# A two-layer gated cross-attention kernel: the first token block's gate is scored inside the last attention units, the second block's inside the expert rounds

## The chip, the cores and the metric

One core of one Trainium2 chip runs the kernel. The metric is the device time of one execution in microseconds (us), taken as the median over runs.

## The reference, cut to what matters

Eight batches of 128 tokens with 256 features (1024 tokens) pass through two layers, each an attention and a mixture of experts. The change touches the seam between the first attention and the first mixture:

```python
x = x + tanh(g_xattn[0]) * L0_xattn(layernorm(x), ctx, ...)   # stage one
x = x + tanh(g_ffn[0]) * L0_ffn(layernorm(x), Wg, W1, W2, W3) # stage two, below
x = x + tanh(g_xattn[1]) * L1_xattn(layernorm(x), ctx, ctx, ...)
x = x + tanh(g_ffn[1]) * L1_ffn(layernorm(x), gate_weight, wi, wo)

# L0_ffn: 8 experts, hidden 176 each, top 2
scores = einsum('btd,ed->bte', x, Wg)
topk_s, topk_i = top_k(scores, 2)
probs = softmax(topk_s)
w = einsum('btk,btke->bte', probs, onehot(topk_i))
for e in range(8):
    h = silu(x @ W1[e].T) * (x @ W2[e].T)
    y = y + w[..., e:e+1] * (h @ W3[e].T)
```

## The kernel before, in words

The program is written engine by engine; the order on each engine is the order of the code, and semaphores hold the engines together. Names of sync, gpsimd, scalar, vector and tensor engine are SP, POOL, ACT, DVE and PE.

**Stage one** has 64 units (8 batches of 8 head groups). `schedule` calls each engine's `step(n, live)` for n = 0 to 72; unit u is at another phase in each step: its projection at n = u, head statistics at u+1, head norms and transposes at u+2, scores at u+3, exponentials at u+4 (`exponentials`, L575), the probabilities' transposes at u+5, values at u+6, rounding to fp8 at u+7 and u+8, and the output projection (`output`, L1296) at u+9, for two units at a time. So steps 64 to 72 only drain. When a batch's eight units are through, DVE adds them to X (L993) and raises `res_done`; the eighth add ends the stage.

**The gate of stage two** needs, for each 128-token tile, the layer norm of X (`tile_stats` L898, `part_rstd` on POOL L468, `tile_norms` L904), PE transposes into PSUM (L1324), an ACT copy in full (`NT`) and one rounded to the matmul's format (`NTH`, L628), the rest `NTL` on DVE (`tokens_low`, L913), scores by PE against WG (`gate_scores`, L1306), the best two and the weights on DVE (`best` L1013, then L1037 to L1055), an exponential on ACT (L688), PE transposes of the weights (L1409), a DVE copy to WTE (L1072), a DMA to DRAM (`wrow`, L385), and DMAs that spread each expert's row over partitions (WT, L391). `TOKENS_AT` = 65 and `EARLY` = 7: tiles 0 to 6 get statistics, norms, transposes and some scores in the drain; tile 7 and all that follows the scores comes after the eighth add, for all 1024 tokens at once.

**Stage two** is 22 rounds v: two blocks (`blk`) of 512 tokens, each with 11 slices j of 128 of the 1408 hidden columns. In a round PE runs `inputs` (L1370: 12 matmuls of 512 columns, two rounds ahead, two PSUM banks alternating) and `mixed` (L1384: 12 matmul pairs of 256 columns, that is 12 instructions). Between them lie ACT's silu (L696), DVE's product `times_silu` (L1062), DVE's product with WT (L1097), ACT's rounded copy HHH (L711) and DVE's rest HHL (L1103). `inputs(v+2)` waits until `times_silu(v)` has freed its bank. W12 and W3 are split into a high part by ACT (L634, L637) and a low part by POOL (L513, L516).

**SP** issues the loads in order: after the eighth add WQ1, CTX and four expert loads of 1 MB (L379 to L382), then `wrow`, then WT for four rounds ahead (`WT_BUFS`), and after round 4's WT 32 DMAs that clear ein and eres (L398, L399).

Of the kernel before, what the change touches and what calls it, by code (L numbers as in the profile page):

```python
# [4 lines left out]
F32 = mybir.dt.float32  # L5
# [40 lines left out]
def flamingo(nc, x_in, ctxT_in, params_in, wqkv_in, wkvx_in, wproj_in, ident_in, w12_in, w3_in, wg_in,  # L46
             table_in, ctx_in, wqkv1_in, gw_in, wiwo_in, out):
    es = ExitStack()
    with es:
# [157 lines left out]
        CTX = place("CTX", [P, NB, DM], F32, at=ctx_at)  # L207
        at = work_at
# [58 lines left out]
        names = """ident_in_s w12_in_s w3_in_s wg_in_s table_in_s ctx1_in_s wqkv1_in_s gw_in_s w12h w12l n_T  # L267
# [46 lines left out]
        TOKENS_AT = UNITS + 1  # L314
# [13 lines left out]
        EARLY = NB - 1  # L328
        PARTS = [range(EARLY), range(EARLY, NB), range(TPB), range(TPB, NB)] + [range(b, b + 1) for b in range(NB)]
# [17 lines left out]
        def _(sp):  # L347
# [15 lines left out]
            def expert_weights(e):  # L363
                sp.dma_start(WI[e][:, :, :], wiwo_in[e, :, 0:KD * I1].rearrange("p (k i) -> p k i", k=KD))\
                    .then_inc(wiwo_in_s[e], 16)
                sp.dma_start(WO[e][:, :, :], wiwo_in[e, :, KD * I1:].rearrange("p (c o) -> p c o", c=NI))\
                    .then_inc(wiwo_in_s[e], 16)

# [9 lines left out]
            sp.wait_ge(res_done, NB)  # L378
            sp.dma_start(WQ1[:, :, :], wqkv1_in).then_inc(Z["wqkv1_in_s"], 16)  # L379
            sp.dma_start(CTX[:, :, :], ctx_in.rearrange("b p d -> p b d")).then_inc(Z["ctx1_in_s"], 16)  # L380
            expert_weights(1)
            expert_weights(2)  # L382

            sp.wait_ge(Z["w_te"], 1)
            sp.dma_start(wrow, WTE[:, :]).then_inc(Z["w_row"], 16)  # L385
            sp.wait_ge(Z["w_row"], 16)
            for v in range(NBLK * NJ):
                blk, j = divmod(v, NJ)
                wait(sp, Z["hh_raw"], v - WT_BUFS + 1)
                for e, p0, p1 in row_segments(j):  # L390
                    sp.dma_start(WT[p0:p1, v % WT_BUFS], wrow[e:e + 1, TB * blk:TB * blk + TB].broadcast_to([p1 - p0, TB]))\  # L391
                        .then_inc(wt_in[v % WT_BUFS], 16)
                if v == 4:
                    sp.wait_ge(Z["zeroed"], 1)
                    for e in range(E1):
                        for h in range(2):
                            at = CAP * e + HALF * h
                            sp.dma_start(ein[at:at + HALF], zeros[0:HALF, :]).then_inc(ein_zero, 16)  # L398
                            sp.dma_start(eres[at:at + HALF], zeros[0:HALF, 0:DM]).then_inc(ein_zero, 16)  # L399
                if v == NJ + 1:  # L400
                    sp.wait_ge(Z["w12h"], NJ)
                    sp.wait_ge(Z["w12l"], NJ)
                    expert_weights(3)
# [21 lines left out]
        def _(pool):  # L425
# [48 lines left out]

            def batch_scale(c, t):
# [12 lines left out]
            def step(n, live):  # L488
# [14 lines left out]
                if n == TOKENS_AT:  # L503
# [3 lines left out]

            part_rstd(1)

            for j in range(NJ):  # L510
                c = slice(P * j, P * j + P)
                pool.wait_ge(Z["w12h"], j + 1)
                nc.gpsimd.tensor_tensor(W12L[:, :, :, c], W12[:, :, :, c], W12H[:, :, :, c].bitcast(F32), ALU.subtract)\  # L513
                    .then_inc(Z["w12l"], 1)
                pool.wait_ge(Z["w3h"], j + 1)
                nc.gpsimd.tensor_tensor(W3L[:, j], W3[:, j], W3H[:, j].bitcast(F32), ALU.subtract)\  # L516
                    .then_inc(Z["w3l"], 1)
# [29 lines left out]
        def _(act):  # L547
# [74 lines left out]
            def tokens_transposed(u, dst, done):  # L622


                act.wait_ge(Z["n_T"], u + 1)
                for t0, t1 in ((0, TPB), (TPB, EARLY)) if u == 0 else ((EARLY, NB),):
                    src = PS[:, t0 // TPB:t0 // TPB + 3:2, P * (t0 % TPB):P * (t0 % TPB + t1 - t0)]
                    last = nc.scalar.activation(dst[:, :, P * t0:P * t1], src, ACT.Identity)  # L628
                last.then_inc(done, 1)
# [6 lines left out]
            def split_w3_high(j):  # L636
                nc.scalar.activation(W3H[:, j], W3[:, j], ACT.Identity).then_inc(Z["w3h"], 1)  # L637

# [9 lines left out]
            def step(n, live):  # L648
# [22 lines left out]
                if n == TOKENS_AT + 2:  # L671
                    tokens_transposed(0, NT, Z["nt_raw"])
# [4 lines left out]
            tokens_transposed(0, NTH, Z["nt_hi"])  # L677
            act.wait_ge(Z["w12_in_s"], 16 * KD)
            act.wait_ge(Z["w3_in_s"], 16)
            for j in range(4):  # L680
                split_w12_high(j)
                if j == 0:
                    act.wait_ge(F_done, UNITS)
                split_w3_high(j)
            tokens_transposed(1, NT, Z["nt_raw"])
            tokens_transposed(1, NTH, Z["nt_hi"])
            act.wait_ge(Z["gap_done"], 1)
            nc.scalar.activation(r8[:, 1], r8[:, 0], ACT.Exp).then_inc(Z["gap_exp"], 1)  # L688
# [935 lines left out]
```

## Time and profile before

| | us |
|---|---|
| median of 3 runs (lowest, highest) | 677.55 (677.05, 680.07) |
| the profiled execution: its time | 676.02 |
| the profiled execution: its span | 674.2 |
| PE, DVE, ACT, POOL busy in the span | 590.0, 493.6, 466.1, 385.4 |
| mean granted TensorE clock | 0.958 |

The span runs from the first to the last instruction; the time has 1.8 us more around it. Times in rows count from the span's start. On a timeline row an entry gives start, duration, engine, line, operation, output<-inputs, shapes and count; the bracket is the idle time before it with what ended it. In this trace one matmul instruction of f32 with moving data of 128x8 or 128x128 in L1279 or L1310 shows as two records, and one of the transposes (L1271, L1324) as one. The granted clock is 1.0 at 2.4 GHz and 0.50 at 1.2 GHz.

### The profile page before, as it was taken

To read this page: it belongs to the slowest core of one execution; us is meant where nothing else is said; L and a number is where in the kernel's file an instruction comes from. 1 tells how busy PE (TensorE), PEld (TensorE's weight loads), DVE (VectorE), ACT (ScalarE), POOL (GpSimd) and SP (SyncE) were. 2 spreads that over 40 slices of the span, in tenths; PEclk is the share of its full clock that TensorE was granted. 3 is DMA by queue.
4 is the path that set the end of the run, shared out by engine and by line. 5 is a ranking of instruction groups with operands and counts; after the bars stand their busy time and mean duration, and the time that the engine had idled before them with its cause. 6 is when DMAs were issued, how large, how long until landed. Compare 5 with 4: busy or idle time off the path is not lost.

```text
span 674.2 us, 13433 instructions
## 1 busy us (share of the span) xinstructions
PE 590.0 (88%) x4083; PEld 537.2 (80%) x4083; DVE 493.6 (73%) x1486; ACT 466.1 (69%) x1450; POOL 385.4 (57%) x758
## 2 busy tenths in 40 slices
PE   0778999999999999999999965889999885199995
PEld 0667889999999989999999855677888675199995
DVE  5999999999999999999999995654474676200111
ACT  5789999999999999999999974432232562122221
POOL 2589988888888878878777724900010144712222
PEclk9989999999999999999999997879999997599998
DMA  8842000000000000000004204565520670491000
GB/s 295 334 79 48 1 0 3 1 2 1 2 1 2 1 1 1 2 1 2 0 3 172 97 7 148 201 181 148 180 77 19 250 280 33 133 246 43 17 18 16
DMA packets 20855, 51.45 MB, mean 76 GB/s; under 512 B 3086, under 2 KB 11866, under 8 KB 18352
## 3 DMA queue, kind: packets, MB, share of 16 engines
q1 hardware_dynamic: 18672, 45.34, 19.5%
q0 software_dynamic: 2112, 5.25, 3.3%
q8 instruction: 34, 0.56, 0.3%
q14 instruction: 37, 0.30, 0.1%
HBM read 45.81 MB, written 7.13 MB: 79 GB/s over the span
## 4 chain that ended last, share of the span: by engine, by line
PE 40%; DVE 29%; POOL 16%; issue 7%; SPq 3%; DMA 2%; ACT 2%; POOLq 0%; DVEq 0%; ACTq 0%
PE PS L1516 6%; PE PS L1379 5%; DVE heads L873 5%; PE PS L1527 5%; DVE st L866 5%; POOL sm L452 5%; PE PS L1252 4%; PE PS L1390 3%; PE PS L1255 3%; PE PS L1279 3%; DVE nmax L860 2%; PE PS L1293 2%; PE PS L1271 2%; DVE prob L879 2%; PE PS L1302 2%
## 5 line engine op out<-in xcount | busy, mean ns | idle before, releaser
L452 POOL TENSOR_TENSOR sm<-sm,consts 128x6 f32<-128x6 f32 (+3 forms) x76 | 120.2, 1582 | 6.0
L440 POOL TENSOR_TENSOR sm<-st 128x6 f32<-128x6 f32 (+3 forms) x76 | 19.1, 251 | 169.1 <-DVE st L1089 89.2
L1252 PE MATMUL PS<-WL,XQ 128*128 128x256 f32 x384 | 100.8, 298 | 11.1 <-DVE WL L851 8.8
L579 ACT ACTIVATE prob<-PS,nmax 128x128 f32<-128x128 f32 x256 | 96.7, 472 | 7.0 <-DVE nmax L860 6.7
L1252 PE MATMUL PS<-WH,XQ 128*128 128x256 f32 x384 | 95.5, 284 | 0.0
L873 DVE TENSOR_SCALAR heads<-heads,sm 128x128 f32<-128x128 f32 x320 | 89.7, 349 | 1.2 <-POOL sm L452 1.0
L1252 PEld LDWEIGHTS PS<-WL,XQ 128*128 128x128 f32 x384 | 73.8, 192 | 12.7 <-issue 9.2
L866 DVE BATCH_NORM_STATS2 st<-heads 128x6 f32<-128x128 f32 x384 | 80.2, 277 | 3.3 <-ACT heads L567 2.0
L613 ACT ACTIVATE CAT<-PS,rsm 128x128 bf16<-128x128 f32 x256 | 79.1, 474 | 3.4 <-PE PS L1293 3.0
L1252 PEld LDWEIGHTS PS<-WH,XQ 128*128 128x128 f32 x384 | 74.1, 193 | 0.0
L579 ACT ACTIVATION_READ_ACCUMULATOR prob<-PS,nmax 128x1 f32 x256 | 73.9, 312 | 0.0
L1279 PE MATMUL PS<-KT,QT 128*128 128x128 f32 x512 | 68.5, 277 | 3.7 <-ACT prob L579 3.7
L587 ACT ACTIVATE QT<-PS,qaff 128x256 f32<-128x256 f32 x128 | 69.9, 639 | 1.7 <-PE PS L1271 1.5
L1223 DVE SCALAR_TENSOR_TENSOR FO<-PS,DIN,DX 80x256 f32<-80x256 f32 x16 | 7.0, 476 | 83.6 <-PE PS L1536 83.6
L1293 PE MATMUL PS<-PT,V 128*128 128x256 f32 x256 | 66.1, 381 | 1.6 <-ACT PT L620 1.6
L1279 PEld LDWEIGHTS PS<-KT,QT 128*128 128x128 f32 x512 | 62.8, 193 | 4.5 <-issue 4.5
L1255 PE MATMUL PS<-WX,CTXT 128*128 128x256 f32 x256 | 65.9, 380 | 0.0
L460 POOL TENSOR_SCALAR heads<-heads,sm 128x128 f32<-128x128 f32 x64 | 58.4, 912 | 6.9
L1271 PE MATMUL PS<-ident,heads 128*128 128x128 f32 x384 | 53.7, 277 | 6.0 <-DVE heads L873 5.8
L595 ACT ACTIVATE KT<-PS,prm 128x128 f32<-128x128 f32 x128 | 57.1, 547 | 0.0
L1271 PEld LDWEIGHTS PS<-ident,heads 128*128 128x128 f32 x384 | 45.4, 142 | 14.7 <-DVE heads L873 10.0
L540 POOL DMA_INDIRECT out<-FO,DIN x16 | 14.6, 912 | 63.2 <-DVE FO L1223 60.8
(189 smaller groups left out, 1552.3 us busy)
## 6 DMA issues: line engine op xcount, KB each, us to landing
WI<-wiwo SPq DMA_DIRECT2D x8, 1024.0 KB, 8.5
WO<-wiwo SPq DMA_DIRECT2D x8, 1024.0 KB, 10.4
wraw<-wqkv SPq DMA_DIRECT2D x7, 768.0 KB, 9.9
W<-w SPq DMA_DIRECT2D x3, 1408.0 KB, 8.3
WX<-wkvx SPq DMA_DIRECT2D x8, 256.0 KB, 10.5
WP<-wproj POOLq DMA_DIRECT2D x4, 512.0 KB, 5.3
WT<-wrow SPq DMA_DIRECT2D x8, 256.0 KB, 3.2
ein<-zeros SPq DMA_DIRECT2D x16, 80.6 KB, 2.0
```

The costliest lines, as they stand in the source:

```text
L452: tt(rows(8, 1), rows(9, 1), const(0, 1), ALU.pow).then_inc(hrstd, 1)
L460: nc.gpsimd.tensor_scalar(head(u, 5), head(u, 5), sm[:, r, MEAN, 5:6], sm[:, r, RSTD, 5:6], ALU.subtract, ALU.mult).then_inc(norm5_done, 1)
L579: last = nc.scalar.activation(prob[:, g % 2, j], pS[:, j], ACT.Exp, bias=nmax[:, g % 2, j:j + 1], accum_out=psum_[:, g % 2, j:j + 1])
L587: last = nc.scalar.activation(QT[:, g % 2, 2 * j:2 * j + 2].rearrange("p j s -> p (j s)"), pTq[:, 256 * j:256 * j + 256], ACT.Identity, sc ...
L613: last = nc.scalar.activation(CAT[:, q % 3, u % 2, j], pO[:, j], ACT.Identity, scale=rsm[:, 4 * g + j:4 * g + j + 1])
L866: last = nc.vector.bn_stats(st[:, g % 2, i], head(u, i))
L873: last = nc.vector.tensor_scalar(head(u, i), head(u, i), sm[:, g % 2, MEAN, i:i + 1], sm[:, g % 2, RSTD, i:i + 1], ALU.subtract, ALU.mult)
L1252: mm(pP[:, at // 512, at % 512:at % 512 + 256], XQ[:, b % 2, t, k], W[:, g, k, at:at + 256], start=(k == 0 and W is WL), stop=(k == KD - 1 ...
L1255: last = mm(pP[:, 1, 256:512], CTXT[:, b, k], WX[:, g, k], start=(k == 0), stop=(k == KD - 1))
L1271: last = nc.tensor.transpose(dst, head(u, i), ident[:, :])
L1279: last = mm(pS[:, j], QT[:, g % 2, j], KT[:, g % 2, j // 2], start=True, stop=True)
L1293: last = mm(pO[:, 2 * j:2 * j + 2], V[:, g // 2, j, g % 2], PT[:, g % 2, 2 * j:2 * j + 2], start=True, stop=True)
```

## The change

Block one (tiles 0 to 3, 512 tokens) and block two (tiles 4 to 7) are now handled apart.

- Block one: `tile_stats` of one tile at each of steps 57 to 60, `part_rstd(0)` on POOL at step 61, `tile_norms(0)` at step 63 (into N0, over the first half of CTXT), PE transposes at 64, NT at 65, NTH at 66, scores at the end of PE's step 66; at step 67 DVE's `tokens_low`, `best(0)`, `mixture_hot(0)`, at 68 `mixture_weights(0)`, at 69 PE's transposes of the weights and `inputs(0)`, at 70 `inputs(1)`. WTE's copy stands at step 69 and `times_silu(0)` at 71 on DVE.
- ACT splits W12's slices 0 to 5 at steps 66 to 70, later ones in rounds 0 to 4 (`W12_AHEAD` = 6), W3's in rounds (`W3_AHEAD` = 3). DVE takes the low parts of slices 0 to 2 (`DVE_LOWS`) in steps 67 to 69.
- Block two: norms on DVE in round 1, transposes, NT and NTH of one k each in rounds 2 and 3, `tokens_low` in 3 and 4, scores in 4, `best` in 5, the exponential and `mixture_hot` in 6, weights in 7, transposes and WTE in 8.
- SP: wrow is written in two halves; the WQ1 and CTX loads come after round 4's WT, the four expert loads one each after those of rounds 5 to 8, the 32 clearing DMAs after 9 and 10 (16 each).

```diff
-        TOKENS_AT = UNITS + 1
+        SIDE = (3, 4)
+        W12_AT = {UNITS + 2: (0,), UNITS + 3: (1,), UNITS + 4: (2,), UNITS + 5: (3,), UNITS + 6: (4, 5)}
+        W12_AHEAD, W3_AHEAD, DVE_LOWS = 6, 3, 3
...
-        PARTS = [range(EARLY), range(EARLY, NB), range(TPB), range(TPB, NB)] + [range(b, b + 1) for b in range(NB)]
+        PARTS = [range(TPB), range(TPB, NB), range(TPB), range(TPB, NB)] + [range(b, b + 1) for b in range(NB)]
...
-            sp.dma_start(wrow, WTE[:, :]).then_inc(Z["w_row"], 16)
...
+                if j == 0:
...
+                    sp.wait_ge(Z["w_te"], blk + 1)
+                    sp.dma_start(wrow[:, cols], WTE[:, cols]).then_inc(Z["w_row"], 16)
+                    sp.wait_ge(Z["w_row"], 16 * blk + 16)
...
+                if v in (5, 6):
+                    up_weights(v - 4)
+                if v in (7, 8):
+                    down_weights(v - 6)
...
+                if v in (9, 10):
...
+                        buf, n = (ein, ROW) if v == 9 else (eres, DM)
+                        sp.dma_start(buf[a:a + HALF], zeros[0:HALF, 0:n]).then_inc(ein_zero, 16)
...
+            split_w12_low(DVE_LOWS)
+            pool.wait_ge(res_done, NB)
+            split_w3_low(0)
             part_rstd(1)
+            for j in range(1, NJ):
+                if j > DVE_LOWS:
+                    split_w12_low(j)
+                split_w3_low(j)
...
+                if n == UNITS + 1:
+                    tokens_transposed(NT, Z["nt_raw"])
+                if n == UNITS + 2:
+                    tokens_transposed(NTH, Z["nt_hi"])
+                    act.wait_ge(Z["w12_in_s"], 16 * KD)
+                if n == UNITS + 4:
+                    gap_exponential(0)
+                for j in W12_AT.get(n, ()):
+                    split_w12_high(j)
...
+                if v + W12_AHEAD < NJ:
+                    split_w12_high(v + W12_AHEAD)
+                if v + W3_AHEAD < NJ:
+                    split_w3_high(v + W3_AHEAD)
+                if v in (2, 3):
+                    tokens_transposed_late(v - 2)
+                if v == 6:
+                    gap_exponential(1)
...
+                i = n - (UNITS - 3 - TPB)
+                if i in PARTS[0]:
+                    dve.wait_ge(res_done, i + 1)
+                    tile_stats(0, i)
+                if n == UNITS - 1:
+                    tile_norms(0)
+                if n == UNITS + 3:
+                    tokens_low((slice(None), slice(None), slice(0, TB)), 1, 1)
+                    best(0)
+                    mixture_hot(0)
+                    split_w12_first(0)
+                if n == UNITS + 4:
+                    split_w12_first(1)
+                    mixture_weights(0)
+                if n == UNITS + 5:
+                    split_w12_first(2)
+                    for i in PARTS[1][:-1]:
...
+                        tile_stats(1, i)
+                    dve.wait_ge(O_done, UNITS)
+                    weights_transposed(0, SIDE[1])
+                if n == UNITS + 7:
+                    times_silu(0)
...
             dve.wait_ge(res_done, NB)
...
+            tile_stats(1, NB - 1)
+            times_silu(1)
             nc.vector.tensor_copy(tri[:, :], tcol["tri"])
...
+                if v == 1:
+                    tile_norms(1)
+                if v in (3, 4):
+                    tokens_low((slice(None), v - 3, slice(TB, 2 * TB)), v - 1, v - 1)
+                if v == 5:
+                    best(1)
+                if v == 6:
+                    mixture_hot(1)
+                if v == 7:
+                    mixture_weights(1)
+                if v == 8:
+                    weights_transposed(1, SIDE[1])
...
+                if n == UNITS:
+                    transpose_tokens()
+                if n == UNITS + 2:
+                    gates_of(0)
+                if n == UNITS + 5:
...
+                    transpose_weights(0, SIDE[1])
+                    inputs(0, 0, 0)
+                if n == UNITS + 6:
+                    inputs(1, 0, 1)
...
+                if v in (2, 3):
+                    transpose_tokens_late(v - 2)
+                if v == 4:
+                    gates_of(1)
+                if v == 8:
+                    transpose_weights(1, SIDE[1])
```

PE, the drain from step 66 to step 69 (WG are the gate's weights, w the mixture's weights, N and N0 the normed tokens). Before:

```order
L1279 MATMUL PS<-KT,QT 128x128 x4
L1293 MATMUL PS<-PT,V 128x256 x2
L1286 MATMUL PS<-ident,prob 128x128 x4
L1324 MATMUL PS<-ident,N 128x128 x14
L1293 MATMUL PS<-PT,V 128x256 x2
L1286 MATMUL PS<-ident,prob 128x128 x4
L1302 MATMUL PS<-WP,CAT 128x256 x8
L1293 MATMUL PS<-PT,V 128x256 x2
L1302 MATMUL PS<-WP,CAT 128x256 x8
L1310 MATMUL PS<-WG,NT 128x8 x4
```

and now:

```order
L1343 MATMUL PS<-KT,QT 128x128 x4
L1377 MATMUL PS<-WG,NT 128x8 x8
L1357 MATMUL PS<-PT,V 128x256 x2
L1350 MATMUL PS<-ident,prob 128x128 x4
L1357 MATMUL PS<-PT,V 128x256 x2
L1350 MATMUL PS<-ident,prob 128x128 x4
L1366 MATMUL PS<-WP,CAT 128x256 x8
L1357 MATMUL PS<-PT,V 128x256 x2
L1415 MATMUL PS<-ident,w_118 8x128 x4
L1434 MATMUL PS<-NTH,W12L 128x512
```

The scores of block one stand ahead of the values of unit 61, and the weights' transposes and `inputs(0)` stand ahead of the output projection of units 60 and 61.

DVE, from step 67's reciprocal to the weights' copy, now:

```order
L912 TENSOR_TENSOR prob<-prob,rinv 128x512
L950 TENSOR_TENSOR NTL<-NT,NTH 128x2x512
L968 COPY sc_111<-PS 128x32
L972 MAX mx_113<-sc_111 128x8 x4
...
L849 TENSOR_SCALAR CAT<-CAT 128x1024
...
L1016 TENSOR_TENSOR W12L<-W_86,W12H 128x4x128
...
L1004 TENSOR_TENSOR oh_117<-oh_117,r_116 128x32 x2
...
L863 TENSOR_TENSOR CAT<-CAT,cm 128x1024
...
L1016 TENSOR_TENSOR W12L<-W_86,W12H 128x4x128
L933 BN_STATS st_55<-X 128x6 x3
L1011 COPY WTE<-PS 8x512
L849 TENSOR_SCALAR CAT<-CAT 128x1024
```

Before, the probabilities' product of step 67 (L879) was followed at once by the roundings of CAT (L816 to L896, three times); now the gate's work lies between them.

ACT, rounds 2 and 6 (sA is the silu, L654 the rounded tokens), now:

```order
L736 ACTIVATE HHH<-tB 128x512
L664 ACTIVATE W12H<-W_86 128x4x128
L667 ACTIVATE W3H<-W_89 128x256
L653 ACTIVATE NT<-PS 128x512
L654 ACTIVATE NTH<-PS 128x512
L673 ACTIVATE sA<-PS 128x512
...
L736 ACTIVATE HHH<-tB 128x512
L667 ACTIVATE W3H<-W_89 128x256
L659 ACT_TABLE_LOAD
L659 ACTIVATE r_116<-r_116 128x4
L673 ACT_TABLE_LOAD
L673 ACTIVATE sA<-PS 128x512
```

Before, a round on ACT held only the silu and HHH; now five of the first rounds hold two splits, and rounds 2, 3 and 6 also work for block two.

## Rows read from the trace of the kernel before

**Rows 1.** The page: granted clock in 40 slices of 16.9 us, in tenths.

```profile
PEclk9989999999999999999999997879999997599998
```

**Rows 2.** The chain of waits, eighth add to round 0 (start us, us, what).

```profile
412.38 0.49 DVE X L993
...
421.90 0.66 DVE mx L1020 x8
...
428.62 0.66 DVE w L1055
...
433.36 1.79 DMA wrow<-WTE
435.16 3.99 DMA WT<-wrow
439.27 0.70 DVE tB L1097
```

**Rows 3.** The chain of waits: clearing DMAs, late WT, `mixed` 5, `inputs` 7, `mixed` 8.

```profile
444.21 0.45 SPq L399
...
458.10 2.80 DMA WT<-wrow
...
463.26 1.70 PE PS L1390 x12
464.96 2.75 PE PS L1379 x12
...
476.07 1.43 PE PS L1390 x12
```

**Rows 4.** Timeline of PE: scores of unit 63, token transposes, gate scores, `mixed` 0.

```profile
396.56 1.13 PE L1279 MATMUL PS<-KT,QT 128*128 128x128 f32 x8 [2.27 <-ACT prob L579]
...
400.31 1.72 PE L1324 MATMUL PS<-ident,N 128*128 128x128 f32 x14 [1.31 <-DVE N L908]
...
407.87 0.96 PE L1310 MATMUL PS<-WG,NT 128*128 128x8 f32 x8
...
441.40 0.58 PE L1390 MATMUL PS<-W3L,HHH 128*128 128x256 f32 x1 [4.01 <-DVE HHL L1103]
```

**Rows 5.** Timeline of DVE, steps 64 to 66 and the gate's work after.

```profile
382.13 1.45 DVE L866 BATCH_NORM_STATS2 st<-heads 128x6 f32<-128x128 f32 x6 [0.22 <-ACT V L572]
...
391.85 2.38 DVE L900 BATCH_NORM_STATS2 st<-X 128x6 f32<-128x256 f32 x7
...
397.81 2.35 DVE L908 TENSOR_SCALAR N<-X,sm 128x256 f32<-128x256 f32 x7 [0.46 <-POOL sm L452]
...
413.24 2.01 DVE L918 TENSOR_TENSOR NTL<-NT,NTH 128x1792 fp32r<-128x1792 f32 x1
...
426.62 1.97 DVE L1052 TENSOR_TENSOR oh<-oh,r 128x64 f32<-128x64 f32 x2
...
432.06 1.27 DVE L1072 COPY WTE<-PS 8x512 f32<-8x512 f32 x2
...
446.82 0.69 DVE L1097 TENSOR_TENSOR tB<-tB,WT 128x512 f32<-128x512 f32 x1
```

**Rows 6.** Timeline of ACT: token copies, a split, the table load, the silu behind it.

```profile
408.27 1.74 ACT L628 ACTIVATE NTH<-PS 128x1024 fp32r<-128x1024 f32 x2
...
425.40 0.61 ACT L634 ACTIVATE W12H<-W 128x512 fp32r<-128x512 f32 x1
...
426.35 1.28 ACT L696 ACT_TABLE_LOAD   x1
427.64 0.60 ACT L696 ACTIVATE sA<-PS 128x512 f32<-128x512 f32 x1
```

**Rows 7.** Timeline of POOL: the last low split of W12.

```profile
436.88 1.29 POOL L513 TENSOR_TENSOR W12L<-W,W12H 128x512 fp32r<-128x512 f32 x1
```

**Rows 8.** Window: length, busy PE, PEld, DVE, ACT, POOL, clock, DMA share, GB/s.

```profile
441.40:446.50 5.10, 5.10 (x24) 5.10 (x25) 3.54 (x6) 2.23 (x4) 0.00 (x0) 0.50 0.67 204
```

**Rows 9.** The page, DMA issues: count, KB each, median us to landing.

```profile
WT<-wrow SPq DMA_DIRECT2D x8, 256.0 KB, 3.2
```

More of the change, by code:

```diff
@@ new lines, in _, with step_of, after, best @@
+            counts, total = {}, [0]
+            def step_of(name):
+                total[0] += 1
+                counts[name] = total[0]
+                return routing, 1
+            def after(name):
+                return routing, counts[name]
+            bc = lambda ap, shape: ap.unsqueeze(2).broadcast_to(shape)
+            def best(blk):
+                t0, t1 = TPB * blk, TPB * blk + TPB
+                dve.wait_ge(Z["scores_done"], blk + 1)
+                nc.vector.tensor_copy(sc8[:, t0:t1], PS[:, SIDE[blk], 8 * t0:8 * t1].rearrange("p (i e) -> p i e", e=8))\
+                    .then_inc(*step_of(f"sc{blk}"))
+                dve.wait_ge(*after(f"sc{blk}"))
+                for i in range(t0, t1):
+                    last = nc.vector.max(mx8[:, i], sc8[:, i])
+                last.then_inc(*step_of(f"two{blk}"))
+                dve.wait_ge(*after(f"two{blk}"))
+                tt(r8[:, 0, t0:t1], mx8[:, t0:t1, 1], mx8[:, t0:t1, 0], ALU.subtract).then_inc(Z["gap_done"], 1)
+                for i in range(t0, t1):
+                    last = nc.vector.max_index(ix8[:, i], mx8[:, i], sc8[:, i])
+                last.then_inc(*step_of(f"ix{blk}"))
+                dve.wait_ge(*after(f"ix{blk}"))
+                nc.vector.tensor_copy(ixf[:, t0:t1], ix8[:, t0:t1, 0:2]).then_inc(*step_of(f"ixf{blk}"))
@@ L1030, in _ @@
-            dve.wait_ge(res_done, NB)
-            tile_stats(1, EARLY)
-            tokens_low(0)
-            tile_norms(1)
-            tokens_low(1)
-            best()
-            tt(r8[:, 0], mx8[:, :, 1], mx8[:, :, 0], ALU.subtract).then_inc(Z["gap_done"], 1)
-            dve.wait_ge(Z["table_in_s"], 16)
-            dve.wait_ge(*after("ixf_done"))
-            for c in range(2):
-                last = tt(oh8[:, c], over_tiles(tcol["iota_e"]), bc(ixf[:, :, c], [P, NB, 8]), ALU.is_equal)
@@ L1067, in _ @@
             nc.vector.memset(zeros[:, ROW - 1:ROW], 1.0).then_inc(Z["zeroed"], 1)
-            times_silu(0)
-            times_silu(1)
-            dve.wait_ge(Z["w_T"], 1)
-            for h in range(2):
-                last = nc.vector.tensor_copy(WTE[:, TB * h:TB * h + TB], PS[0:E0, 5 + h])
-            last.then_inc(Z["w_te"], 1)
             dve.wait_ge(gate_done, 1)
@@ new lines, in transpose_weights, with inputs @@
+            def transpose_weights(blk, bank):
+                pe.wait_ge(Z["w_done"], blk + 1)
+                for i in PARTS[blk]:
+                    last = nc.tensor.transpose(PS[0:E0, bank, P * (i % TPB):P * (i % TPB) + P], w8[:, i], ident[:, :])
+                last.then_inc(Z["w_T"], 1)
+            def inputs(v, blk, j):
+                if j < DVE_LOWS:
+                    pe.wait_ge(Z["w12l_first"], j + 1)
+                else:
+                    pe.wait_ge(Z["w12l"], j - DVE_LOWS + 1)
+                pe.wait_ge(Z["nt_hi"], 1 + KD * blk)
+                pe.wait_ge(Z["nt_lo"], 1 + KD * blk)
+                if v == 1:
+                    pe.wait_ge(Z["gap_done"], 1)
+                if v >= 2:
+                    pe.wait_ge(Z["tb_done"], v - 1)
+                for which in range(2):
+                    n = 0
+                    for k in range(KD):
+                        for W, NN in ((W12L, NTH), (W12H, NTL), (W12H, NTH)):
+                            last = mm(PS[:, 2 * which + v % 2], W[:, k, which, P * j:P * j + P],
+                                      NN[:, k, TB * blk:TB * blk + TB], start=(n == 0), stop=(n == 5))
+                            n += 1
+                last.then_inc(Z["ab_done"], 1)
```

286 lines of the change are left out of this document (125 added, 161 removed).

## The prediction

> **What bounds the kernel now.** The page comes first. Its clock row [rows 1] is at 9 and above in attention, and falls to 7, 8 and 7 in the three slices from 405 to 455 us: there the kernel is neither in attention nor in full expert rounds. The chain of waits says what fills that gap. The eighth add stands at 412.38, and then nothing but one serial string follows: last tile's norm, scores, top two, weights, their way through DRAM (1.79 and 3.99), and the product with WT at 439.27 [rows 2]. PE's timeline shows the price: the first `mixed` starts at 441.40 [rows 4], 29.0 us after the add. The four `inputs` that PE can do meanwhile are done with room to spare. From there PE sets the pace: a round is 1.43 + 2.75 = 4.18 us, with `mixed` 8 starting at 476.07 and ending at 477.5 [rows 3]. So I measure two distances: to the start of `mixed` 0 (441.4), and from there to the end of `mixed` 8 (36.1 us), behind which the two programs do the same.
>
> **Part one, the drain: the eighth add comes later.** In the drain ACT, DVE and PE hand units to each other and any of the three can be the late one.
> Off the string: seven statistics (2.38) and seven norms (2.35), both between exponentials that wait for them [rows 5]: 4.7 us.
> On it: four statistics at steps 57 to 60, 0.34 each by the same row, 1.4 together, against DVE pauses of 0.22 us or more a step [rows 5]; I take 0.7 (0 to 1.4). Four norms at step 63, 1.3. Both copies (1.0 each, from 1.74 for 1792 columns) and a W12 split (0.6) on ACT [rows 6], 2.6, and the gate scores on PE in front of unit 61's values: 8 matmuls are 16 records, and 8 records took 0.96 [rows 4], so 1.9. ACT's and PE's parts overlap for about one, I take 3.5 of the 4.5. POOL's norm at step 61 falls into its pauses, since the heads it prepares are used a step later; at nothing, at most the 1.0 of one lost pause.
> Then DVE in steps 67 to 69, all ahead of the last rounding of CAT: NTL 1.2 (2.01 for 1792 columns), best two and one-hot 2.0, weights 1.5, three low splits 2.1 (0.69 each, as the product of 512 columns), three statistics 1.0, WTE 0.6 [rows 5]: 8.4. The two estimates for the small operations (3.5) are half of the eight-tile chain before, which took 7.4 us from the first maximum to the end of the weights' sum [rows 2]. After that `times_silu(0)` 0.7.
> Sum: 0.7 + 1.3 + 3.5 + 8.4 + 0.7 − 4.7 = 9.9. The eighth add starts at about 422.3 instead of 412.4.
>
> **What then lies before `mixed` 0.** WTE is written near 417, wrow and WT take 1.8 and 3.2 [rows 2, 9] with no megabyte in front of them, so WT is there by 422.3. From the add's start: add 0.5, one statistic 0.4, `times_silu(1)` 0.7, the constants about 1.3, WT product 0.7, HHH 0.6, HHL 0.7 and handovers 0.6, 5.5 in all: 427.8. PE needs the same: two `inputs` of 2.75 behind the last output projection (it ended just before the add). Hence `mixed` 0 at 427.8, if PE runs at full clock, 13.6 earlier.
> It will not quite. Before, the clock stood at 1.0 while PE paused 2.27 us [rows 4, 1], and was at 0.50 after the pause of 4 us in front of `mixed` 0, and for its first 5.1 us, in which 24 records took 5.10 instead of 2.86 [rows 4, 8]. Now PE has about 4 us with nothing between unit 63's values, which end near 409.8 (2.7 later than before: 0.8 by the terms so far, and 1.9 in which ACT waits for the gate's gap, behind NTL and the maxima, before it scales unit 62 and 63), and the weights, ready near 413.6, since best two, one-hot and weights are worked out on DVE meanwhile. I let `inputs(0)` run at 1.2 GHz: 2.75 becomes 5.1 to 5.5, everything behind it 2.6 later. `mixed` 0 at 430.4: **11.0 us gained**; between 8 and 13.6.
>
> **Part two, rounds 0 to 8.** Nine `mixed` and seven `inputs` at full clock are 32.1 [rows 3], so 4.0 of the 36.1 are loss: 2.2 by the half clock (5.10 instead of 2.86 [rows 8]), which I have put into part one, and most of the rest by the late WT of round 5, which landed at 460.9 with `mixed` 5 waiting until 463.26, because SP had 32 clearing DMAs at 0.45 each in front of it [rows 3]. Now 16 stand behind WT 9 and 16 behind WT 10, 7.4 us each; WT runs up to four rounds (16.7 us) ahead, so 14.8 us are covered. Left: 32.4, with 0.3 for handovers.
> Added on PE: 8 token transposes, 1.0 (14 took 1.72 [rows 4]); gate scores 1.9 [rows 4]; four weight transposes 0.5: 3.4.
> Added waits: in rounds 2 and 3 ACT stands with NT and NTH behind PE's transposes, and the next silu behind ACT. From the transposes' end: two copies 1.2, silu 0.6, `times_silu` 0.7 [rows 5, 6], handovers 0.1, against `mixed`'s 1.43 on PE: 1.2 each time. In round 8 DVE waits for the weights' transposes and copies WTE (0.6) before `times_silu(9)`: 0.1. Sum 2.4.
> POOL's splits now run beside rounds 0 to 7 (before it was done at 438.2, in front of round 0 [rows 7]). DVE's products read two SBUF tiles like POOL's split; with POOL busy, two products of 64 columns took 1.97 [rows 5], far above what their size asks. At nothing if they miss each other, 1.29 [rows 7] in each of the four tight rounds otherwise: 0 to 5.2. I take 1.0, near the low end, because POOL works half of a round and only a wait on the tight rounds shows. The Trainium skill (SBUF — State Buffer, "SBUF: two separate sides") says this pair of ports is an exclusive lock, held for the whole instruction; by that rule alone, met every time, the upper end would hold and the forecast would be 4 us later.
> The Exp in round 6 needs two table loads. The row: 1.28, and the silu 1.29 behind its start [rows 6]. A split (0.4), two loads and the Exp put silu 7 some 3.2 us behind HHH(6); `times_silu(7)` is due 5.6 us after `inputs(7)` (`mixed` 5, `inputs` 8, `mixed` 6), and by the walk through the rounds it comes 4.9 after it: nothing. The Trainium skill (ScalarE: Activation LUTs, "What ACT_TABLE_LOAD costs") gives 2.66 a switch with the drain and advises against switching sets; by that the silu would be 2.7 later and the sum 2 worse, but the row shows no drain.
> Expert loads of 1 MB now stand between WT loads (3.2 to landing [rows 9]), one a round, against four rounds of lead: nothing. The second half of wrow (1.8 + 3.2) follows WTE in round 8 and ends about when the product of round 11 wants it; `mixed` 11 stands 5 us later: nothing.
> Rounds 0 to 8: 32.4 + 3.4 + 2.4 + 1.0 = 39.2, **3.1 us lost**.
>
> **The sum.** 11.0 − 3.1 = 7.9 us. The profiled execution took 676.02 (span 674.2), so it would be 668.1; the median of the three runs shown is 1.5 above it, 677.55, and against that the forecast is **669.6 us**. About 0.5% (3.4 us) is what a measurement of this kernel can tell from no change.
>
> **The rivals.**
> A, the clock holds: the pause in the drain stays short, as 2.27 did, and POOL and DVE miss each other. 2.6 + 1.0 more: 666.0. For it: I have been careful with small operations. Against: PE has little work from 400 on. Chance 0.17.
> B, the expected gain goes back into the drain: the gate's small steps cost nearly as much for four tiles as for eight (7 instead of 3.5 us, if most of it is fixed cost), the statistics cost their full 1.4, and the rounds' waits double to 4.8. That is 3.5 + 0.7 + 2.4 = 6.6 less, a gain of 1.3: 676.2. For it: the drain is serial, each handover counts. Against: small operations of before were slowed by POOL. Chance 0.13.
> C, slower: PE's clock does not recover. Pauses of 1.2 in rounds 1, 2 and 3, behind a half-clock drain, keep TensorE at 1.2 GHz; a round is then about 7.9 instead of 4.18, 3.7 more, though the 2.4 of waits vanish in it. Rounds 0 to 4 so: 18.5 − 2.4 = 16.1 − 7.9: 8.2 slower, 685.8. It decides from (7.9 + 3.4 + 2.4) / 3.7, nearly four slow rounds. For it: before, PE needed 5 us of steady work to get its clock back [rows 8]. Against: in that stretch it did, with the same matmuls, and 2.27 of pause did not cost it. Chance 0.08.
>
> **How the numbers follow.** Forecast 0.62, A 0.17, B 0.13, C 0.08. The range: gains from 13.6 (A, with the statistics hidden and few waits) to 2.0 (most of B) give 664.0 to 675.5, leaving out C and the far half of B. Faster by over 0.5%: forecast, A and a little of B, less the forecast's worst end, 0.81; within 0.5%: 0.11; slower: 0.08.
>
> **What would show it.** The eighth add at 421 to 426 us (right), its wait before it DVE's CAT rounding; `mixed` 0 at 428 to 432; the clock at 0.50 for some 5 us between 413 and 422 and 1.0 from round 0 on; PE pauses of about 1.2 us behind `mixed` 2 and 3 ended by `times_silu`; no wait for WT anywhere; `mixed` 8 ending near 469.6 in that trace. Wrong, if the add is beyond 429, if a clock of 0.50 stands in rounds 2 to 8, if DVE's products of 512 columns often take over 1 us there, or if WT ends a wait.

## The result, and the profile after

The changed kernel takes 671.72 us in the median of 4 runs (670.67 to 672.63), the kernel before 678.27 on the same chip (677.05 to 680.07, 4 runs): a ratio of 0.991 with a 95% interval of 0.988 to 0.993, so 6.5 us faster. The forecast was 669.6, within 664.0 to 675.5. Run again in a later set beside 11 runs of before, it took 671.89 us, ratio 0.9915 (0.9897 to 0.9932). The profiled execution took 672.63 us (span 670.7, before 674.2): its gain of 3.4 us is smaller than the medians' 6.5, and the working below explains the 3.4.

First the page's clock row, to be held against [rows 1]:

```profile
PEclk9989999999999999999999988989999997599998
```

The three slices from 402 to 453 us now read 8, 9 and 8 instead of 7, 8 and 7, and the one ahead of them (386 to 402), which read 9, reads 8. The windows show where 0.50 still is (length, busy PE, PEld, DVE, ACT, POOL with counts, clock, DMA share, GB/s):

```profile
398.00:404.00 6.00, 6.00 (x29) 5.53 (x29) 2.51 (x4) 1.51 (x3) 0.00 (x0) 0.55 0.00 0
...
410.00:414.00 4.00, 1.13 (x4) 0.68 (x4) 3.72 (x12) 3.31 (x9) 0.87 (x1) 1.00 0.00 0
414.00:420.00 6.00, 4.89 (x17) 3.71 (x18) 5.79 (x15) 1.59 (x4) 0.39 (x1) 0.72 0.02 5
420.00:430.00 10.00, 10.00 (x54) 8.19 (x53) 5.73 (x13) 4.31 (x10) 4.45 (x10) 1.00 0.49 127
430.00:436.00 6.00, 2.97 (x26) 2.79 (x24) 5.92 (x7) 1.32 (x4) 5.09 (x5) 1.00 1.05 313
436.00:440.00 4.00, 4.00 (x11) 3.15 (x12) 1.25 (x2) 1.45 (x3) 1.81 (x2) 0.57 0.86 292
440.00:470.00 30.00, 27.34 (x164) 23.82 (x163) 19.37 (x42) 14.13 (x26) 10.55 (x10) 1.00 0.67 207
```

There are three such stretches: around 400, around 417, and 436 to 440, which is already in the rounds. PE's timeline answers to [rows 4] (L1377 gate scores, L1357 values, L1415 weight transposes, L1434 `inputs`, L1479 `mixed`; single rows of longer groups):

```profile
397.74 1.22 PE L1343 MATMUL PS<-KT,QT 128*128 128x128 f32 x8 [2.13 <-ACT prob L602]
398.75 3.43 PE L1377 MATMUL PS<-WG,NT 128*128 128x8 f32 x16
402.03 2.05 PE L1357 MATMUL PS<-PT,V 128*128 128x256 f32 x4
...
415.11 0.60 PE L1415 MATMUL PS<-ident,w 128*8 128x128 f32 x4 [3.82 <-DVE w L1007]
...
429.90 0.28 PE L1479 MATMUL PS<-W3L,HHH 128*128 128x256 f32 x1
...
435.98 0.58 PE L1434 MATMUL PS<-NTH,W12L 128*128 128x512 f32 x1 [3.03 <-DVE tB L1023]
```

`mixed` 0 starts at 429.90 (forecast 430.4), 11.5 us earlier than before. The third stretch follows a pause of 3.03 us ahead of `inputs(4)`. PE's waits over rounds 0 to 8 (for whom, us, times, longest):

```profile
PE PS L1434 <- DVE tB L1023: 5.7, 4, 3.0
```

and the end of that piece in the chain of waits, to be held against [rows 3]:

```profile
460.22 1.28 ACT L659
...
461.73 1.28 ACT L673
...
463.03 0.61 ACT sA L673
463.63 0.02 issue
463.66 0.70 DVE tB L1023
464.36 0.14 issue
464.49 2.99 PE PS L1434 x12
...
472.36 1.43 PE PS L1479 x12
```

`mixed` 8 ends at 473.79 where it ended at 477.5, and the 3.7 us reach the end of the program nearly whole: the last round of block two ends at 524.43 instead of 527.86, and the span is 3.5 shorter. So all of the difference lies in the two distances of the prediction. Rounds 0 to 8 took 43.9 us, 7.8 more than before, where 3.1 more were forecast. What stands in front of `inputs(4)` is on DVE and POOL:

```profile
429.38 0.63 ACT L736 ACTIVATE HHH<-tB 128x512 fp32r<-128x512 f32 x1 [0.53 <-DVE tB L1149]
430.05 1.15 DVE L1155 TENSOR_TENSOR HHL<-tB,HHH 128x512 fp32r<-128x512 f32 x1 [0.70 <-ACT HHH L736]
431.12 4.12 DVE L941 TENSOR_SCALAR N<-X,sm 128x256 f32<-128x256 f32 x4
435.16 0.68 DVE L1023 TENSOR_TENSOR tB<-sA,PS 128x512 f32<-128x512 f32 x1
```

```profile
428.77 3.02 POOL L497 TENSOR_TENSOR W3L<-W,W3H 128x256 fp32r<-128x256 f32 x3
431.75 1.34 POOL L492 TENSOR_TENSOR W12L<-W,W12H 128x512 fp32r<-128x512 f32 x1
433.05 0.77 POOL L497 TENSOR_TENSOR W3L<-W,W3H 128x256 fp32r<-128x256 f32 x1
433.78 1.31 POOL L492 TENSOR_TENSOR W12L<-W,W12H 128x512 fp32r<-128x512 f32 x1
```

Four norms of 128x256 take 4.12 us, the same kind that took 2.35 for seven before [rows 5]. Record by record they are 0.82, 1.38, 0.81 and 1.35 us long and end at 431.94, 433.24, 433.97 and 435.24. POOL is busy without a gap through all of it, and its splits end at 431.79, 433.09, 433.82 and 435.09: the two engines take turns, and each norm ends 0.15 us behind one split. Just before, the W3L splits took 1.0 each, where the one at 425.18 took 0.75. Only after the norms can DVE do `times_silu(2)`, for which `inputs(4)` waits.

### The profile page after: what moved, and what is told of

It is laid out like the page before. It is cut to its first block, busy times and chain, and to the rows that moved or that the text cites. A ratio compares the mean times of both kernels' runs of the same rounds, so it can differ in the third digit from the quotient of the medians.

```text
span 670.7 us, 13481 instructions
## 1 busy us (share of the span) xinstructions
PE 589.7 (88%) x4083; PEld 536.6 (80%) x4083; DVE 499.0 (74%) x1501; ACT 468.8 (70%) x1454; POOL 384.4 (57%) x755
## 4 chain that ended last, share of the span: by engine, by line
PE 46%; DVE 27%; POOL 14%; issue 7%; ACT 3%; DMA 1%; POOLq 0%; DVEq 0%; SPq 0%; ACTq 0%
PE PS L1434 7%; PE PS L1603 6%; PE PS L1316 6%; PE PS L1614 5%; DVE heads L906 4%; DVE st L899 4%; POOL sm L466 4%; PE PS L1343 3%; PE PS L1319 3%; PE PS L1479 3%; PE PS L1357 3%; PE PS L1335 2%; PE PS L1366 2%; DVE nmax L893 2%; PE PS L1350 2%
## 5 line engine op out<-in xcount | busy, mean ns | idle before, releaser
L466 POOL TENSOR_TENSOR sm<-sm,consts 128x6 f32<-128x6 f32 (+2 forms) x76 | 119.8, 1576 | 6.0
L454 POOL TENSOR_TENSOR sm<-st 128x6 f32<-128x6 f32 (+2 forms) x76 | 17.3, 228 | 112.6 <-DVE st L1141 57.5
L1357 PE MATMUL PS<-PT,V 128*128 128x256 f32 x256 | 67.1, 385 | 2.8 <-ACT PT L643 2.8
## 6 DMA issues: line engine op xcount, KB each, us to landing
WX<-wkvx SPq DMA_DIRECT2D x8, 256.0 KB, 10.3
```

The lines of the kernel that those rows point to most:

```text
L466: tt(rows(8, 1), rows(9, 1), const(0, 1), ALU.pow).then_inc(hrstd, 1)
L1357: last = mm(pO[:, 2 * j:2 * j + 2], V[:, g // 2, j, g % 2], PT[:, g % 2, 2 * j:2 * j + 2], start=True, stop=True)
```

## The experiments

Each ratio is against before on the same chip. Experiments 1 to 4 ran in one set (before 679.04 us, 11 runs); 5 to 7 and the changed kernel again ran in another, on another chip (before 678.12, 11 runs). The first row is from the result above. So the medians of 1 to 4 have no changed kernel beside them: with the medians as they are, 1, 2 and 3 gain 2.8, 2.6 and 2.4 us on it, by the ratios 3.6, 3.7 and 3.2.

Two distances are read in each trace: the start of `mixed` 0, and from there to the end of `mixed` 8. A third column is needed, because the traces differ already before anything that the experiments edit: PE's scores of unit 63 start anywhere from 397.74 to 400.71 us. It gives the distance from these scores to `mixed` 0, the drain alone.

| kernel | median us | ratio (95%) | `mixed` 0 | scores of unit 63, from there to `mixed` 0 | `inputs(4)` waits, takes | rounds 0 to 8 |
|---|---|---|---|---|---|---|
| before | | | 441.40 | 396.56, 44.8 | | 36.1 |
| changed | 671.72 | 0.991 (0.988 to 0.993) | 429.90 | 397.74, 32.2 | 3.03, 4.58 | 43.9 |
| changed, again | 671.89 | 0.9915 (0.9897 to 0.9932) | 428.43 | 398.70, 29.7 | 3.04, 4.44 | 43.8 |
| 1 POOL clear of the norms | 668.96 | 0.9854 (0.9835 to 0.9873) | 431.19 | 400.71, 30.5 | 0.29, 3.02 | 39.6 |
| 2 silu first | 669.09 | 0.9852 (0.9834 to 0.9869) | 427.97 | 397.96, 30.0 | 3.05, 5.46 | 41.8 |
| 3 gates later | 669.32 | 0.986 (0.984 to 0.988) | 426.53 | 398.13, 28.4 | 3.05, 4.57 | 43.9 |
| 4 loads together | 688.76 | 1.0154 (1.0131 to 1.0176) | 445.42 | 398.64, 46.8 | 0.43, 3.00 | 42.5 |
| 5 POOL later too | 667.74 | 0.9861 (0.9833 to 0.989) | 428.99 | 399.38, 29.6 | 0.47, 2.99 | 40.5 |
| 6 three together | 661.56 | 0.9769 (0.9745 to 0.9792) | 424.82 | 399.38, 25.4 | 0.48, 2.97 | 37.5 |
| 7 three and a swap | 660.89 | 0.9756 (0.9738 to 0.9774) | 423.05 | 398.21, 24.8 | 0.47, 2.98 | 38.1 |

**1. POOL kept clear of the norms.**

```diff
+            for j in range(DVE_LOWS, DVE_LOWS + 3):
+                split_w12_low(j)
             pool.wait_ge(res_done, NB)
             split_w3_low(0)
             part_rstd(1)
+            split_w3_low(1)
+            split_w3_low(2)
+            pool.wait_ge(ln_done, NB)
```

> Edit: on POOL the low splits W12L(4) and W12L(5) are issued before the wait for the eighth add, and the splits from round 3's on wait until the four norms of block two are done. Nothing is computed otherwise. Theory P (POOL and DVE get in each other's way): the four norms on DVE in round 1, 4.12 us beside the splits, come back to about 1.4, the low split of the gated product before them from 1.15 to 0.69; the pause of PE before inputs(4), 3.03 us, shrinks to under 0.3, and the granted clock stays at 1.0 in rounds 2 and 3, so that inputs(4) takes 2.8 to 3.0 instead of 4.58. Gain 3.1 + 1.7 = 4.8 against the changed kernel: 666.9 us. Rival Q (the norms are slow for another reason, X or N's place or the wait for the statistics): norms stay near 4, time 671 to 672. Rival R (the pause goes, the clock falls anyway): 668.6.

Measured 668.96 us. The norms, and the window over rounds 2 and 3:

```profile
431.35 1.15 DVE L1159 TENSOR_TENSOR HHL<-tB,HHH 128x512 fp32r<-128x512 f32 x1 [0.70 <-ACT HHH L740]
432.42 1.37 DVE L945 TENSOR_SCALAR N<-X,sm 128x256 f32<-128x256 f32 x4
...
433.71 0.68 DVE L1027 TENSOR_TENSOR tB<-sA,PS 128x512 f32<-128x512 f32 x1
```

```profile
432.00:440.00 8.00, 7.12 (x47) 6.17 (x45) 4.18 (x9) 3.66 (x8) 3.86 (x4) 1.00 1.05 331
```

4.12 became 1.37, the pause 0.29, and the clock is 1.0 where it was 0.57. Rounds 0 to 8 take 39.6 us, 4.3 less than the changed kernel. Theory P holds; Q is out (same data and same wait for the statistics, another duration), and so is R. One part of the expectation was missed: the low split ahead of the norms stayed at 1.15 instead of 0.69, for two W3L splits (430.07 to 431.95) still ran beside it. The 4.3 are therefore what the norms cost, and not all that POOL costs.

That less than the 4.8 arrived (2.8 by the medians, 3.6 by the ratios) lies ahead of round 0. In this trace the scores of unit 63 started only at 400.71, behind a stretch at 0.50 from 389 to 392 that no other trace has, and that stands ahead of everything the edit touches:

```profile
400.71 1.13 PE L1347 MATMUL PS<-KT,QT 128*128 128x128 f32 x8 [2.14 <-ACT prob L606]
```

The drain from there took 30.5 us, between the 32.2 and the 29.7 of the changed kernel. One cost in it is the edit's own: three splits ran on POOL beside DVE's rounding and low split (1.66 and 1.78 us instead of 0.69), and PE waited for the last rounding:

```profile
424.83 1.05 PE L1370 MATMUL PS<-WP,CAT 128*128 128x256 bf16 x8 [1.19 <-DVE CAT L933]
```

**2. The silu ahead of the token copies.** On ACT `silu(v + 1)` stands in front of `tokens_transposed_late(v - 2)` in rounds 2 and 3, and is left out at the start of rounds 3 and 4.

```diff
                 if v in (2, 3):
+                    silu(v + 1)
                     tokens_transposed_late(v - 2)
```

> Edit: in rounds 2 and 3 ACT does the silu of the next round before the two copies of the transposed tokens of block two instead of behind them. Theory: the pauses of PE of 1.05 us each before inputs(5) and inputs(6), which times_silu(3) and (4) end, fall away: 2.1 us less than the changed kernel, 669.6 us. Rival: the copies are then late themselves, and what waits for them (the low split of the tokens, the second half of the transposes) pushes the products of rounds 3 and 4 back by the same: 671.7 us, with the pauses at another instruction.

Measured 669.09 us. PE's waits in rounds 0 to 8 were 5.7 us, four times; now a single one is left:

```profile
PE PS L1436 <- DVE tB L1025: 3.0, 1, 3.0
```

The two pauses of 1.05 are gone and nothing took their place. The third, 0.6 us behind the two table loads of round 6, went too, most likely because PE comes there later after a slower `inputs(4)`: in experiments 6 and 7, where `inputs(4)` runs at full clock, a wait of 0.28 and 0.25 is left there. Rounds take 41.8 us, 2.1 less, though `inputs(4)` ran at 0.50 for its whole length and took 5.46.

**3. The gate scores a step later.**

```diff
-                if n == UNITS + 2:
+                if n == UNITS + 3:
                     gates_of(0)
```

> Edit: the 16 gate score products of block one are moved one step later on PE, from in front of the values of unit 62 to behind its transposed probabilities. Theory G (they stand in the way of the last exponentials): the values start at 398.7 instead of 402.0 and take 1.0 instead of 2.05, ACT's four CAT copies and the last exponentials behind them come 4.3 us earlier, and so does all that follows on the way to the weights: 667.4 us. Rival H (the clock falls at the same time after the same pause of PE, whatever is queued there): the other work runs at 0.50 instead, the gain is the 1.9 of the scores at full clock or less: 669.8 us. Rival I (scores, their copy and the best two become the late ones, for DVE waits for the scores): within 0.5 of 671.7.

Measured 669.32 us. Theory G's mechanism is right, but the size is nearer to H's. The scores, in a window at 0.55, had stood between unit 63's scores and the values, ACT's CAT copies wait for the values, and the last exponentials stand behind the copies. Now:

```profile
404.68 1.44 PE L1357 MATMUL PS<-PT,V 128*128 128x256 f32 x4 [0.77 <-ACT PT L643]
411.73 0.60 PE L1415 MATMUL PS<-ident,w 128*8 128x128 f32 x4 [2.08 <-DVE w L1007]
```

The weight transposes start at 411.73 instead of 415.11, `mixed` 0 3.4 us earlier than in the first trace of the changed kernel and 1.9 earlier than in the second. Counted from the scores of unit 63 the drain is 28.4 us: 3.8 less than in the first trace, but only 1.2 to 2.1 less than in the four others that have the gate scores in the old place (29.6 to 30.5). The clock fell here too (0.82 in 396 to 400, 0.76 in 400 to 404), so the work in the scores' place ran slowly. It need not: in experiments 6 and 7, with the same order on PE, it stood at 1.00 from 398 to 402 and fell only at 403.5 to 404.5. Whether the order changes the clock is open. Rounds 0 to 8 take 43.9 us, just as long: this cost is the drain's alone.

**4. The loads in one piece again.** Six loads, 5.2 MB (five of 1024 KB, one of 192), are issued ahead of the weights' store, behind the eighth add, and taken out of rounds 4 to 8.

> Edit: only the part of the change that spreads the loads is undone: the two loads of the next stage and the four one megabyte loads of experts 1 and 2 are issued together ahead of the round trip of the weights, behind the eighth add, as before the change. Theory: the store of the weights leaves after 424.6 plus six issues (about 3 us) instead of at 418.6, and behind 4.5 MB on the same queue; at 350 to 440 GB/s of the rows of before that is 10 to 13 us of transfer, so the first raw product goes from 426.7 to between 436 and 441 and the kernel is slower than the changed one by 9 to 14 us: 681 to 686 us, slower than the kernel before. Rival (the weights' transfers are not held up by the loads): only the 9 us that the store leaves later counts less 2 us of slack, 676 to 679 us.

Measured 688.76 us, more than the 681 to 686 forecast for it. The chain shows the store itself behind the loads, where it took 1.79 before [rows 2], and PE's pause. The store landed at 439.25, as the expectation has it, but WT's 3.91 still follow it, and the expectation had no room for them:

```profile
426.88 12.35 DMA wrow<-WTE
439.25 3.91 DMA WT<-wrow
```

```profile
445.42 0.58 PE L1474 MATMUL PS<-W3L,HHH 128*128 128x256 f32 x1 [16.92 <-DVE HHL L1150]
```

So the spread is what lets the rest of the change pay: without it, early weights wait for their transfer, and the kernel is 9.7 us slower than before the change. Two things are in this: the store is issued at 426.88 instead of 418.6, 8.3 us later, and it then takes some 10 us longer.

**5. The splits later as well.** As 1, with `pool.wait_ge(cat_done, UNITS // 2)` ahead of the three W12 splits.

> Edit: as in the first experiment (POOL's low splits kept away from the four norms of round 1), and all three low splits W12L(3) to (5) wait on POOL until the last rounding of the attention output is done, so that they fall into DVE's pause before the eighth add. Theory: rounds 0 to 8 take 39.6 us as in the first experiment, and what that one lost in the drain (weights transposed 1.5 us later, the output projection waiting 1.19 us for the rounding) is not lost; the product 0.97 us on DVE in the weights' chain comes back to 0.16. Gain against the changed kernel 4.3 + 0.8 = 5.1: 666.6 us. Rival: the drain's place is the clock's doing and not the splits': 668.4 as the first experiment. Second rival: the splits are now late for inputs(3), with a pause of PE there of 1 or more, 668 or more.

Measured 667.74 us where 666.6 was expected; its ratio is not told apart from the first experiment's. `mixed` 0 came 2.2 us sooner (428.99), of which 0.9 lies in the drain (29.6 instead of 30.5), and the rest ahead of it. But rounds took 40.5 instead of 39.6, because W3L(1) now came late for `mixed` 1. What is won on one side of POOL's queue is partly paid on the other:

```profile
431.06 0.35 PE L1484 MATMUL PS<-W3L,HHH 128*128 128x256 f32 x1 [0.48 <-POOL W3L L497]
```

**The changed kernel again.**

> No edit: the changed kernel once more, beside the others of this set, as their yardstick and to see how much of a profiled run's drain is the run's own. Expected 671.7 us within 1; if the clock of the drain differs from run to run, the stretch at 0.50 behind the last scores of stage one is not the 6 us of the first profile, and the start of round 0 moves by 1 to 2 us with it, while rounds 0 to 8 take 43.9 us again within 0.5 or up to 1 more where inputs(4) runs at 0.50 to its end.

671.89 us; rounds 43.8. The drain's clock does differ between executions of one program. Here one stretch of 0.50 reaches from about 400 to 414 and `inputs(0)` runs at full clock (2.98 us); in the first trace there were two, and `inputs(0)` took 4.59. `mixed` 0 moved by 1.5 us with it, and by 2.4 if counted from the scores of unit 63, which started 1.0 later here:

```profile
402.00:414.00 12.00, 9.67 (x32) 7.07 (x31) 6.34 (x28) 5.79 (x21) 0.00 (x0) 0.51 0.00 0
414.00:434.00 20.00, 16.39 (x92) 13.49 (x92) 17.78 (x33) 9.71 (x21) 10.86 (x15) 1.00 0.53 148
```

Differences of up to 1.5 us at the start of `mixed` 0, or of up to 2.4 in the drain, are therefore not evidence by themselves; the rounds' length repeats to 0.1.

**6. Experiments 5, 2 and 3 together.**

> Edit: the last one, with the silu of rounds 3 and 4 ahead of the token copies on ACT, and the gate scores of block one a step later on PE. Theory (three separate causes, each on the path): the gains add: rounds 0 to 8 take 39.6 - 2.1 = 37.5 us, with no pause of PE over 0.3, and round 0 starts 3.4 + 0.8 us earlier; 43.9 - 37.5 + 4.2 = 10.6 off the changed kernel: 661.1 us. Rival (one bound hides behind another, transfers of WT or the splits of POOL): less than 8 of it, 663.7 or more, with a pause of PE that names it.

Measured 661.56 us, against 661.1 forecast. PE's waits in rounds 0 to 8 are all in two lines; the two of 0.5 are longer than the 0.3 that was expected at most:

```profile
PE PS L1441 <- DVE tB L1030: 0.8, 2, 0.5
PE PS L1486 <- POOL W3L L497: 0.5, 1, 0.5
```

Rounds take 37.5 us, as worked out, 6.4 less than the 43.9: the gains of experiments 1 and 2 (4.3 and 2.1) add. The match hides two differences of nearly the same size. Experiment 5, which stands under this one, has 40.5 and not 39.6; and the order on ACT is worth 3.0 here instead of 2.1, since `inputs(4)` runs at full clock with and without it.

The drain is less clear. Against experiment 5, whose scores of unit 63 start at the same 399.38, it is 4.2 us shorter (25.4 instead of 29.6), where experiment 3 alone gave 1.2 to 2.1. The clock had a part in this: its stretch at 0.50 is about 3.4 us long here and some 13 in experiment 5, and it starts late:

```profile
399.38 1.13 PE L1350 MATMUL PS<-KT,QT 128*128 128x128 f32 x8 [2.14 <-ACT prob L607]
...
404.56 2.08 PE L1364 MATMUL PS<-PT,V 128*128 128x256 f32 x4 [1.06 <-ACT PT L648]
```

How much of the 4.2 is the edit's and how much the clock's is not shown. The time is 10.3 us below the changed kernel and 16.6 below the one before, both in the same set.

**7. And `inputs(0)` ahead of the weights' transposes.**

```diff
-                    transpose_weights(0, SIDE[1])
                     inputs(0, 0, 0)
+                    transpose_weights(0, SIDE[1])
```

> Edit: the same three, and on PE the products of inputs(0) stand ahead of the transposes of the weights of block one, for which PE waits 2 to 3.8 us in every profile so far, and which inputs(0) does not need. Theory: inputs(0) begins 2.1 us or more earlier, the transposes fall behind it without a wait, and the weights' round trip through memory, 3 us long with 2 us to spare, is 0.9 us later and stays hidden: 2 us less than the three, 659.1 us. Rival: the rounding of the attention output or the round trip becomes the last to end, and the time is that of the three, 661.1, or up to 1 more.

Measured 660.89 us where 659.1 was expected; the intervals overlap with 6, so a further gain is not shown by the times. In the trace `inputs(0)` starts at 408.02 instead of 411.95, but `mixed` 0 only 1.8 earlier, and 1.2 of that stands already at the scores of unit 63. The swap took 0.6 us from the drain, and the rounds are 0.6 longer (38.1), so the trace has no gain of its own. The rival is right, for the rounding of the attention output ends last, and then POOL's split:

```profile
416.54 1.05 PE L1373 MATMUL PS<-WP,CAT 128*128 128x256 bf16 x8 [1.07 <-DVE CAT L936]
...
425.71 0.36 PE L1486 MATMUL PS<-W3L,HHH 128*128 128x256 f32 x1 [0.99 <-POOL W3L L497]
```

## Why the prediction was right, and which terms were not

The mechanism was right: the gate's string ahead of round 0 gets shorter by some 11 us, and the rounds pay part of it back. The size of the second part was not, and that the time still lies well inside the range is partly luck. For the profiled execution the working gives 668.1, and it took 672.63. For the medians the miss is only 2.1 us, since the profiled execution of before, 676.02, lies below all 26 other runs of before (lowest 676.19), and 2.25 below the median of 678.27. Where it was faster, no run shows. Two of the prediction's own signs of being wrong came: a clock of 0.50 in round 2, and DVE operations of 512 columns over 1 us in the rounds (1.15, 1.23, 1.70).

**Part one, 11.0 forecast, 11.5 in the first trace (13.0 in the second).** The total held, and the small operations on DVE too: NTL 1.22, weights from 413.04 to 414.96. Two of its steps were not as described.
- *"The eighth add's wait before it DVE's CAT rounding."* In the first trace the add (424.61, forecast 422.3 at full clock) waits 2.85 us for PE's last output projection, because `inputs(0)` at half clock stands in front of it; in the second, where it ran at full clock, PE did wait for the rounding (0.23 us) and the add came at 423.14.
- *The gate scores priced at 1.9, the clock expected at 0.50 only between 413 and 422.* It fell at 399, behind a pause of 2.13 us; before, it had stayed at 1.0 behind one of 2.27 [rows 4]. The scores took 3.43, the values behind them 2.05 instead of 1.13, on the way to the last exponentials. I had taken that pause of before as proof that such a one is harmless, and passed over another in the same trace: behind a pause of 2.46 us at 411.29, the clock of before stood at 0.50 from about 412 to 425. Experiment 3 puts the place at 1.2 to 2.1 us against the four traces like it, and at 3.8 against the first. `mixed` 0 still came as forecast. Of the 2.6 us set aside for a slow `inputs(0)`, 1.6 were spent in it (4.59 instead of 2.98), and 2.4 more went into the scores and values at half clock; so other terms (most likely the 3.5 for ACT and PE and the pauses between units) were too high by about as much, and which of them was not tried.

**Part two, 3.1 us of loss forecast, 7.8 measured.** This is the step that failed, and its mis-sized term is POOL's.
- *PE's added work 3.4, the pauses of 1.2 in rounds 2 and 3:* right. The work is 3.0 (transposes 0.45 twice, gate scores 1.68, weights 0.44). The pauses were 1.05 each and ended by `times_silu`; experiment 2 removes them and takes 2.1 us from the rounds.
- *Not in the sum:* an `inputs` behind any wait took 2.98 to 3.01 from its first start to its last end, where one that follows without a wait adds 2.75 to the chain; four times, 1.0 us. So 32.4 + 3.0 + 5.7 of waits + 1.6 of half clock + 1.0 = 43.7 of the 43.9.
- *"POOL's splits … I take 1.0, near the low end."* It cost 4.3, inside my bounds of 0 to 5.2 and near the upper one; experiment 1 takes just that out. I had looked for the conflict in the products of 512 columns, and priced a hit at one split. The hit was the four norms of block two, which I had not counted in the rounds at all as exposed work: each was delayed by about one POOL instruction, 2.7 us together, with 0.5 on the low split in front, which experiment 1 leaves in place. A pause of 3.03 us followed, and with it the half clock, 1.6 us more in `inputs(4)`: a second effect that my term had no place for. The Trainium skill (SBUF — State Buffer, "SBUF: two separate sides") calls the port pair an exclusive lock held for the whole instruction. The rows agree with it (a norm 0.34 by itself; 0.82 to 1.38 beside POOL, each ending 0.15 us behind a split). The term by that rule, 5.2, is nearer to the 4.3 than my 1.0; the time by it, 4 us later than my 669.6, is about as far above the measured 671.72 as mine is below.
- *"Two table loads … nothing."* 0.6 us: silu 7 came at 463.03 and PE waited for it. The loads took 1.28 each, as in the row, and the silu started 0.02 behind the second, so the price was right and the slack was not. In experiment 2, with the pauses of rounds 2 and 3 gone, no pause stands there.
- *No wait for WT:* right, though a WT took 4.1 us to landing instead of 3.2 [rows 9]. Experiment 4 puts a number on it: some 17 us, if the loads stand in front of the store.

**The rivals.** A's clock did not hold, and its 666.0 was not met. B looked for the loss in the drain's small steps and in doubled waits of rounds 2 and 3. The steps were as cheap as I took them and those waits did not double; the loss was in round 1. C did not happen. The clock fell in round 2 of four traces and was back within 6 us in each.

Sum in the profiled execution: 11.5 − 7.8 = 3.7 at `mixed` 8, 3.5 in the span. The median's gain is larger, 6.5 us. The profiled execution of the changed kernel, the one of its two traces with the longer drain, took 0.91 us more than its median, and the profiled one of before 2.25 less than its own; that makes up the difference.

## What to carry to other kernels

When work moves from an idle stretch of POOL into rounds where DVE is in use, go through DVE's operations there by kind and look for the ones that share the SBUF ports, down to the small ones. The operation to find is not the largest, but the one that stands in front of what PE waits for next; a wait in POOL's queue at that place, with the splits done earlier, gave 4.3 us in the rounds and cost 1.19 us of PE's time where the early splits met DVE's last rounding (0.48 where they came later). On an engine that serves two chains, put what feeds the round ahead of what feeds a later block (2.1 us for one swap on ACT), and put a small piece of new work behind, not in front of, the instruction that the next engine's last steps hang on.

A pause of PE is to be priced with its clock: 3 us of waiting here cost 4.6, and 5.5 in experiment 2. And before a drain is compared between two traces, count from a point that no edit touches: here the traces were up to 3.0 us apart ahead of it.

## What the runs showed of the hardware

- DVE beside POOL: four `tensor_scalar` of 128x256 on SBUF took 4.12 us with POOL's splits running, 1.37 without; the low split of 512 columns 1.15 against 0.69, a raw product of 512 columns up to 1.70 (all in the changed kernel and experiment 1), a cast of 128x128 1.36 in experiment 7 against 0.27. `times_silu`, which has one input in PSUM, took 0.66 to 0.70 in all these rounds, with POOL at work or not.
- The clock: it fell in the drain of all nine traces of changed kernels. In seven it fell 0.4 to 1.6 us after the scores of unit 63 had started, behind a pause of 2.13 or 2.14 us. In experiments 6 and 7 the same pause left it at 1.0, and it fell some 5 us later, around a pause of 1.06. The pause of 2.27 us in the trace of before left it at 1.0 too, one of 2.46 there did not. The stretch at 0.50 that followed was about 7 us in one execution and some 13 in another of the same program. In round 2 it fell behind a pause of 3.03 to 3.05 us in four traces, and never where the pause was 0.29 to 0.48.
- A store of 16 KB issued right behind 5.2 MB of loads on the same queue took 12.35 us (experiment 4); one of 32 KB took 1.79 before, when the loads ahead of it had landed.
